# An attention and expert-routing pipeline: the order of key copies, gate scores and expert choice at the joints of its rounds

### What does this kernel compute?

```python
h = concatenate([tok(x, W), txt(x_txt, w)], axis=1)          # 16 x 164 x 256
h = h + attention(layernorm(h))                              # 16 heads, latent keys and values
xn = layernorm(layernorm(h)) * ln_gamma + ln_beta            # of the feed-forward block
abel_out = gelu(xn @ abel_w + abel_b)
logits = xn @ moe_gate_w + moe_gate_b                        # 8 experts
topw, topi = top_k(logits, 2)
moe_out = sum over the two: softmax(topw) * (gelu(xn @ ew1[e] + eb1[e]) @ ew2[e] + eb2[e])
moe_out = moe_out @ expm(gens[0]) @ expm(gens[1]) @ expm(gens[2])
gate = sigmoid(concatenate([abel_out, moe_out]) @ gc_w + gc_b)
out = h + abel_out * (1 - gate) + moe_out * gate
```

### What was edited?

Three places are edited. ScalarE's `probs` loses its patch part to a new `patch_probs`, and in round 2 the key copy `k_out` stands between the two. TensorE signals each of the three tiles of gate scores by itself (`s_ag_mm` counts three for a pair), and VectorE adds the bias to the first tile ahead of `find_slots` and to the other two behind it. `pick_experts` loses its counting part to a new `count_experts`, which runs behind `y_out` in round 3.

```diff
--- before.py
+++ after.py
@@ -488,7 +488,7 @@
 
             sp.wait_ge(s_y_tr, 2 * PAIRS)
             sp.wait_ge(s_h_res, PAIRS + 1)
-            sp.wait_ge(s_ag_mm, PAIRS)
+            sp.wait_ge(s_ag_mm, 3 * PAIRS)
             for e in range(5, E):
                 load_w2(e)
             sp.dma_start(eb2.rearrange("p e n -> p (e n)"),
@@ -829,12 +829,12 @@
                 pe.wait_ge(s_xnT_cp, c + 1)
                 for (u, at), bank in zip(((0, PROWS), (1, PROWS + 128), (2, 0)), banks):
                     n = ROWS[u]
-                    if u == 2 and ranked is not None:
-                        ranks(ranked, 7, BESIDE)
                     if u == 2 and y_count is not None:
                         pe.wait_ge(s_yt, y_count)
                     last = acc(ps[0:n, bank, 0:D + E], [(xnT[:, k, at:at + n], wag[:, k, :]) for k in range(2)])
-                last.then_inc(s_ag_mm, 1)
+                    if u == 1 and ranked is not None:
+                        ranks(ranked, 7, BESIDE)
+                    last.then_inc(s_ag_mm, 1)
 
 
             def product(bank, lhsT, rhs, start=True):
@@ -1221,6 +1221,9 @@
                         r = Pt[rp][:, i, STEP * b:STEP * b + NQ]
                         last = act.activation(r, r, ACT.Exp, scale=-1.0, bias=low[rp][:, b, i:i + 1])
                     last.then_inc(s_probs, 1)
+
+            def patch_probs(n, rp):
+
                 act.wait_ge(s_masked, 3 * n + 3)
                 for i in range(4):
                     r = Pp[rp][0:PROWS, i, :].rearrange("p (g n) -> p g n", g=2)[:, :, 0:NPATCH]
@@ -1315,13 +1318,14 @@
                 if k == 2 and at:
                     norm_scale(s_ln2_var, s_ln2_rs, c, step, rstd, 0, 6)
                 probs(n, k % 2)
+                if k == 2 and not last:
+                    k_out(a, 1 - par, 0, 6)
+                patch_probs(n, k % 2)
                 if k == 1 and not last:
                     lat_out(a)
                 if k == 1 and last:
                     power_out(3, X2, 2, 6)
                     power_out(4, XT, 0, 7)
-                if k == 2 and not last:
-                    k_out(a, 1 - par, 0, 6)
                 if k == 1 and at == 0:
                     norm_scale(s_ln1_var, s_ln1_rs, 2, step, rstd1, 6, 12)
                 if k == 3 and at == 1:
@@ -1571,12 +1575,13 @@
                 dve.wait_ge(s_xn_tr, c + 1)
                 dve.tensor_copy(xnT, ps[:, bank:bank + 2, 0:TP]).then_inc(s_xnT_cp, 1)
 
-            def ag_out(c, banks):
-                dve.wait_ge(s_ag_mm, c + 1)
-                for u, bank in enumerate(banks):
-                    n = ROWS[u]
+            def ag_out(c, banks, us=(0, 1, 2)):
+                for u in us:
+                    bank, n = banks[u], ROWS[u]
+                    dve.wait_ge(s_ag_mm, 3 * c + u + 1)
                     last = dve.tensor_tensor(tile3(pre_all, c, u), ps[0:n, bank, 0:D + E], agb[0:n, :], ALU.add)
-                last.then_inc(s_ag_ev, 1)
+                if 2 in us:
+                    last.then_inc(s_ag_ev, 1)
 
             def pick_experts(c, p):
 
@@ -1591,6 +1596,9 @@
                     last = dve.max_index(where[:, u, :], best[:, u, :], logit[:, u, :])
                 step(last)
                 step(dve.tensor_copy(chosen[:], where[:, :, 0:2].rearrange("p u k -> p k u")))
+
+            def count_experts(c, p):
+
                 dve.tensor_copy(xrow[p][:, :, D + 2], chosen[:, 1, :])
                 cells = [128, 2, 3, E]
                 step(dve.tensor_tensor(onehot[:], named[:].unsqueeze(1).to_broadcast(cells),
@@ -1753,10 +1761,12 @@
                     pick_experts(e, par)
                 if k or at:
                     y_out(q, of, g)
+                if k == 3 and at > 1:
+                    count_experts(e, par)
                 if k == 0 and at > 1:
-                    dve.wait_ge(s_ag_mm, e + 1)
+                    ag_out(e, (6, 7, 4), (0,))
                     find_slots(j - 3, 1 - par, 7, BESIDE)
-                    ag_out(e, (6, 7, 4))
+                    ag_out(e, (6, 7, 4), (1, 2))
                 if k == 1 and at:
                     patch_rows(c, 4)
                     add_attention(c)
@@ -1813,9 +1823,9 @@
             step.loop(before[0] + MIDDLE_STEPS * (PAIRS - 4))
             c = PAIRS - 1
             y_out(8 * PAIRS - 2, 1, 3)
-            dve.wait_ge(s_ag_mm, c)
+            ag_out(c - 1, (6, 7, 4), (0,))
             find_slots(c - 2, 1, 7, BESIDE)
-            ag_out(c - 1, (6, 7, 4))
+            ag_out(c - 1, (6, 7, 4), (1, 2))
             text_rows(c, 1)
             patch_rows(c, 3)
             first_level(0)
@@ -1826,13 +1836,15 @@
             for g in range(3):
                 exponential(g)
             pick_experts(c - 1, 0)
+            count_experts(c - 1, 0)
             dve.wait_ge(s_e_ready, 3)
             squared(1, 0)
-            dve.wait_ge(s_ag_mm, PAIRS)
+            ag_out(c, (6, 7, 2), (0,))
             find_slots(c - 1, 0, 7, BESIDE)
-            ag_out(c, (6, 7, 2))
+            ag_out(c, (6, 7, 2), (1, 2))
             squared(2, 1)
             pick_experts(c, 1)
+            count_experts(c, 1)
             squared(3, 2)
             dve.wait_ge(s_sq_ev, 3)
             squared(4, 0)
```

### What did one profiled run look like?

One profiled execution on the slowest core, in us unless ns is written; L12 is line 12 of the kernel. 1 busy time (PEld: TensorE's weight loads), 2 busy tenths in 40 slices (PEclk: granted clock), 3 DMA queues, 4 the chain that ended last, 5 costly groups with the idle time before them and its releaser, 6 DMA issues.

```text
span 658.7 us, 16076 instructions
## 1 busy us (share of the span) xinstructions
PE 560.8 (85%) x4649; PEld 447.2 (68%) x4650; DVE 372.2 (57%) x1852; ACT 341.6 (52%) x984; POOL 203.8 (31%) x210
## 2 busy tenths in 40 slices
PE   6598886988888787888896996999999999999395
PEld 4365554656555555756674875888999999999284
DVE  7244688495766949476497663333434444344167
ACT  1138876675775767576554021255555555555121
POOL 7400404031435353113336453012222222222460
PEclk9798998898999999898986998999999999999699
DMA  8939999400001010000100143245767777665553
GB/s 267 270 113 312 349 349 345 135 3 18 28 1 44 0 43 1 18 28 2 44 1 1 43 140 109 80 148 193 225 209 209 217 204 220 211 206 172 201 202 112
DMA packets 67247, 90.18 MB, mean 137 GB/s; under 512 B 5856, under 2 KB 48320, under 8 KB 67072
## 3 DMA queue, kind: packets, MB, share of 16 engines
q1 hardware_dynamic: 61824, 75.51, 37.1%
q0 software_dynamic: 5376, 14.11, 6.2%
HBM read 51.37 MB, written 38.22 MB: 136 GB/s over the span
## 4 chain that ended last, share of the span: by engine, by line
issue 27%; PE 26%; DVE 23%; POOL 8%; ACT 7%; another core or an unknown queue 4%; DMA 3%; SPq 2%; DVEq 0%; POOLq 0%; ACTq 0%
PE ps L674 8%; POOL eod L655 7%; PE ps L843 5%; ACT arena L1183 4%; DVE arena L1518 3%; DVE arena L1566 2%; ACT arena L1222 2%; PE ps L784 1%; PE ps L798 1%; DVE stats L1478 1%; PE ps L723 1%; PE ps L759 1%; DVE arena L1522 1%; PE ps L791 1%
## 5 line engine op out<-in xcount | busy, mean ns | idle before, releaser
L1183 ACT ACTIVATE arena<-ps 128x512 f32<-128x512 f32 (+3 forms) x249 | 122.9, 544 | 153.6 <-PE ps L851 32.6
L655 POOL DMA_INDIRECT eod<-arena,backi x48 | 46.5, 969 | 163.9 <-DVE arena L1890 163.6
L1104 PE MATMUL ps<-arena 128*128 128x128 f32 x768 | 93.7, 275 | 0.7 <-ACT arena L1183 0.7
L1113 PE MATMUL ps<-arena 128*128 x384 | 91.0, 379 | 0.0
L1395 ACT ACTIVATE arena<-ps,eb1T 128x128 f32<-128x128 f32 x192 | 54.7, 367 | 68.6 <-issue 58.2
L1104 PEld LDWEIGHTS ps<-arena 128*128 128x128 f32 x768 | 89.6, 192 | 1.0 <-ACT arena L1183 1.0
L1222 ACT ACTIVATE arena<-arena,low 128x164 f32<-128x164 f32 x256 | 85.9, 434 | 1.4 <-DVE low L1518 1.4
L595 POOL DMA_INDIRECT xg<-xrow,slots x48 | 47.1, 981 | 93.3 <-DVE slots L1612 80.2
L1113 PEld LDWEIGHTS ps<-arena 128*128 128x128 f32 x384 | 69.1, 190 | 8.0
L1890 DVE SCALAR_TENSOR_TENSOR arena<-ps,share,eb2w 128x256 f32<-128x256 f32 x48 | 23.2, 484 | 87.0 <-PE ps L1113 60.5
L674 PE MATMUL ps<-arena 128*72 128x256 f32 (+5 forms) x240 | 68.0, 426 | 4.2 <-issue 4.1
(11 more groups left out here) (205 smaller groups left out, 903.1 us busy)
## 6 DMA issues: line engine op xcount, KB each, us to landing
arena<-in_ew SPq DMA_DIRECT2D x56, 512.0 KB
xg<-blank SPq DMA_DIRECT2D x21, 1088.0 KB, 13.1
arena<-xg SPq DMA_DIRECT2D x48, 136.0 KB
arena<-eod SPq DMA_DIRECT2D x8, 512.0 KB
out<-arena SPq DMA_DIRECT2D x16, 128.0 KB
arena<-in_patches SPq DMA_DIRECT2D x3, 432.0 KB
arena<-eod SPq DMA_DIRECT2D x8, 144.0 KB
arena<-in_eb SPq DMA_DIRECT2D x1, 1024.0 KB
```

The costliest lines, as they stand in the source:

```text
L655: pool.indirect_dma_start(out=eod, out_offset=bass.IndirectOffsetOnAxis(ap=backi[:, t:t + 1], axis=0), in_=eo[t % 2], in_offset=None).then ...
L1104: last = pe.matmul(ps[:, 1 + p, m * 128:(m + 1) * 128], w1[p][:, k, m * 128:(m + 1) * 128], tokT[p][:, k, :], start=(k == 0), stop=(k == 1))
L1113: last = pe.matmul(ps[:, 4 + p, 0:D], hidT[p][:, k, :], w, start=(k == 0), stop=(k == 3))
L1183: return act.activation(o, i_, ACT.Copy)
```

### What were the times without the change?

| what | value |
|---|---|
| median of 3 runs | 658.87 us (657.07 to 663.07) |
| profiled execution | 660.49 us, span 658.7 us |
| granted TensorE clock, mean share of full speed | 0.941 |
| busy: PE, PEld, DVE, ACT, POOL | 85%, 68%, 57%, 52%, 31% of the span |
| chain that ended last, by engine | issue 27%, PE 26%, DVE 23%, POOL 8%, ACT 7% |
| L1222 exponentials of the texts (ACT) | 256, busy 85.9 us |
| L1227 exponentials of the patches (ACT) | 128, busy 34.7 us |

### What was expected?

The prediction took a chain of waits alternating between TensorE and VectorE as the bound. Gains of 4.8 + 6 + 1.5 = 12.3 us at most, 10.5 kept, gave 648.4 us, range 643.5 to 654.5.

### What happened to the run time?

The kernel now needs 2.3% more time.

| | before | changed |
|---|---|---|
| median of 10 runs each | 656.76 us (652.4 to 663.07) | 671.77 us (666.66 to 678.65) |
| ratio to before | 1 | 1.0234 (95% interval 1.0197 to 1.0271) |
| span of the profiled execution | 658.7 us | 669.7 us |
| granted TensorE clock from 125 to 360 us, share of full speed | 0.94 | 0.85 |

A forecast was written before the change was run, and what follows sets the result against it.

The forecast's parts named there:

- The gate additions: After the gate scores: first addition and slots move into VectorE's idle time, so nearly all TensorE's wait goes, about 6 us.
- GpSimd only follows: In a middle pair, waits alternate between TensorE and VectorE at the joints of the rounds; ScalarE and GpSimd follow.
- stalls that may eat some of the gain: VectorE's unexplained stalls in round 1 may absorb some of the 12.3 us, so 10.5 us was kept.
- The counting behind the outputs' copy: Before round 0: copy comes 0.84 us earlier, counting fits VectorE's idle gap at no cost; 6 x 0.8 = 4.8 us.
- the keys ahead of the patch exponentials: Before round 3: about 1.1 us of exponentials leave from ahead of ScalarE's key copy; 1 to 2 us, from first two pairs.
- The sum of 12.3 us: Gains at the three joints, 4.8 + 6 + 1.5 us, at most; 10.5 us of it kept.
- The strongest way to slower: Counting misses its gap, delaying every mask by 0.84 us; round 1 stalls swallow the rest: 664 us; over 1% slower 0.04.

### Why was the prediction wrong?

The main cause: in round 1 of a pair, TensorE runs beside GpSimd's six indirect sends in both orders, but with the gate additions earlier three or four signals of TensorE in a pair reached the other engines late (by 1.8 to 3.2 us in one pair) where one had before. From 125 to 350 us VectorE and ScalarE had 16 waits, 45.9 us in all, that a late signal ended; before, 5 waits of 15.7 us. With the gate part alone on the kernel before, the time was 672.2 us (ratio 1.0244); with all of the change but that part, 651.2 us (0.9956). With the sends of the first five pairs left out, the change was a gain of 13.2 us, 647.1 to 633.9 us. That it takes both, the sends and the new order, is shown by these runs; by what means they meet is not.

- *The gate additions: TensorE's wait for them goes, about 6 us.* The wait did go, 6.7 us to nothing. Without sends, the stretch of round 1 from TensorE's first scores to its output turns of the patches fell by about as much, from 9.0 to 7.8 us in a pair. The step that failed is the one behind it: that what TensorE does in the time won is done as fast as before, and that slots which come earlier are merely early for GpSimd. In a pair with sends, patch turns that were on record as done at 208.72 us let ScalarE go on only at 211.72 us. The same stretch took 14.8 us where it had taken 10.4, so 4.4 us of the 6.0 that this pair lost (43.0 us in place of 37.0) lay in it.
- *GpSimd only follows.* It was read off the chain of waits, in which GpSimd stood nowhere at these joints. An engine can cost others time without a semaphore between them: the sends show in the waits only as a releaser that the profile can't name. Such a row stood in the profile before, 15.7 us of VectorE in round 1. The prediction saw it as stalls that may eat some of the gain; it was the sign of what could grow. In the order before, leaving the sends out brought 1.1% (647.1 us, ratio 0.9886); in the changed order it brought about 38 us (671.8 to 633.9 us).
- *The counting behind the outputs' copy, 4.8 us, and the keys ahead of the patch exponentials, 1 to 2 us.* The direction was right and the size was not: both together gave 2.9 us. TensorE's waits that they were to shorten fell from 23.1 to 17.5 us, but all of it at the keys (10.1 to 4.2 us). The wait before round 0 stayed at 13.3 us although its copy came earlier: the longest of the six fell from 4.7 to 2.6 us, and the other five grew from 8.3 to 10.7 us together. The likely reason is that earlier keys brought TensorE sooner to that wait. No run has the counting or the keys alone, and why only half of the 5.6 us came to the time is not settled.
- *The sum of 12.3 us.* Without the sends the gain was 13.2 us, but that the two are close is partly luck. The gate additions did what was forecast, 1.2 us in a pair. The wait before round 0 fell from 15.9 to 11.7 us, near the 4.8 forecast, but only the last of the six pairs gained (6.3 to 1.0 us); the wait for the keys fell by 5.9 us and not by 1 to 2. What was missing is a term, the collision with the sends, and it was larger than the sum.
- *The strongest way to slower.* It was priced at a loss of 5 us (664 us); 15 us were lost, and by another mechanism than the one named, the counting in front of the masks. With counting and keys alone the kernel was not slower at all, and in the profile the counting fits its gap.

What holds the signals up is only partly settled. Sends of 16 rows with 0.10 MB a pair, in place of 0.71 MB, left the kernel at 677.1 us, so the amount of data isn't the cause; the number of packets, 192 in place of 288, isn't ruled out. Held back until VectorE had written the text rows of round 1, the same sends met TensorE's later products, whose signals came late in turn, and the kernel took 658.6 us: better than 671.8, still not faster than before. It stays open what the sends share with TensorE's completions, why the order before, with the same sends beside the same round, met only one late signal in a pair, and whether TensorE ended late or only its signal came late. The trace can't tell the last two apart: the Trainium skill, "Perfetto Trace Analysis", section "Tensor Engine Instruction (MATMUL, LD_WEIGHTS)", says that the end of a matmul in the profile is estimated and that the semaphore follows when PSUM has acknowledged the write. The rows here agree with that, 3.0 us between the end on record of the patch turns and the start of the copies that wait for them.

### What carries over to other kernels?

Before work is moved forward into a stretch, look at what runs there without any semaphore to it, above all indirect sends from GpSimd; a wait whose releaser the profile can't name is a cost of that kind, and it may grow as more signals fall into the stretch. A pair or an iteration in which the suspected neighbour is still silent is a free control: here TensorE's stretch of round 1 fell from 9.0 to 7.8 us in the pair without sends, and grew from 10.4 to some 15 us in the pairs with them. To test such a cause, leave the neighbour out in both orders, and vary its size apart from its number.

### What did the runs show of the hardware?

Indirect sends issued by GpSimd went with late completions of TensorE: in one pair of the changed kernel six issues took about 7.4 us of GpSimd in all, signals came up to 3.2 us late, and one ScalarE wait was 5.70 us. How many signals are late depends on the order of the work: with the same six sends beside the same round, the order before had one in a pair. Sends of less data did not help: with 16 rows each, ScalarE's longest wait in the same round grew to 9.18 us. From 120 to 350 us, where the sends were left out, no late signal was left in either order.
